# First adjacency of a graph layer in two column halves, its inputs in another order on two queues, and expert ranks from a running count

## What was changed

Weights and the transposed x come first on the sync queue, then, once the weights are there, columns 0 to 511 of the first adjacency in four pieces, the transposed x and x of batch 1, the biases, and columns 512 to 1,023; x of batch 0 comes by ScalarE's queue. The third x and the next adjacency are issued when the second piece of the right half has landed. Degrees and their roots are computed for each half by itself, and the aggregation of batch 0 is split by source blocks, so that blocks 0 to 3 need the left half's degrees alone for the first half of the targets. The weights are centred in two halves in two PSUM banks, the first projections go to six banks, and five matmuls on ones run on TensorE at the start. In step 1 a projection stands ahead of the first aggregation block. For the ranks, VectorE sums the picks along the token blocks by a scan, and TensorE takes three matmuls in place of 16; before the last batch's aggregation ends, the ranks of the batch before it stand three blocks later. Several further lines only rename or renumber semaphores.

```diff
-        picked = sb("picked", [P, T, NE], BF16)
+
+        picked = sb("picked", [P, NE, T], BF16)
+        picked_upto = sb("picked_upto", [P, NE, T], BF16)
+        not_first = sb("not_first", [P, NE, T], BF16)
...
-        first_proj_ps = [*bank[4:6], *bank[2:4]]
-        w_centred_ps = bank[7][:, 0:GN + GP]
+        first_proj_ps = [*bank[4:6], *bank[2:4], *bank[0:2]]
+        second_proj_ps = first_proj_ps[0:4]
+
+        deg_0_rows_ps, deg_0_ps = [bank[6][:, 0:P], bank[7][:, 0:P]], [bank[6][:, P:2 * P], bank[7][:, P:2 * P]]
+        W_HALF = (GN + GP) // 2
+        w_centred_ps = [bank[7][:, 0:W_HALF], bank[6][:, 0:W_HALF]]
...
+            def load_adj_half(h):
+
+
+                for q in range(QT):
+                    part = [a.rearrange("p (c n) -> p c n", c=T)[:, 2 * q:2 * q + 2, h * N // 2:(h + 1) * N // 2]
+                            for a in (adj_sb[:, 0, :], adj_t[0, :, :])]
+                    sp.dma_start(part[0], part[1]).then_inc(adj_0_loaded[h][q], 16)
...
             sp.dma_start(w_raw[:, 0:GN + NE], weights).then_inc(w_loaded, 16)
-            load_rows(0, 0)
             load_turned(0, 0)
+            sp.wait_ge(w_loaded, 16)
+            load_adj_half(0)
             load_turned(1, 1)
             load_rows(1, 1)
             for dst, src in ((b_gate_sb, b_gate), (b_router_sb, b_router)):
                 sp.dma_start(dst[:, :], src).then_inc(s_const, 16)
-            load_adj(0, 0)
+            load_adj_half(1)
+
+            sp.wait_ge(adj_0_loaded[1][1], 16)
             load_rows(2, 0)
             load_adj(1, 1)
             step(0, 0, prev=False)
...
+            pool.memset(ones_f[:, :], 1.0).then_inc(ones_ready, 1)
...
-            pool.memset(ones_f[:, :], 1.0)
...
+            pool.affine_select(out=not_first[:, :, :],
+                               in_=ones_bf[:, 0:NE * T].rearrange("p (e t) -> p e t", t=T),
+                               compare_op=ALU.is_gt, fill=0.0, base=0, pattern=[[0, NE], [1, T]], channel_multiplier=0)
...
                 pe.wait_ge(picked_ready, b + 1)
-                flat = picked[:, :, :].rearrange("p t e -> p (t e)")
-                pe.matmul(rank_ps, before[:, :], flat, start=True, stop=False, skip_group_check=True)
-                for s in range(1, T):
-                    pe.matmul(rank_ps[:, s * NE:], ones_bf[:, :], flat[:, 0:(T - s) * NE], start=False,
-                              stop=(s == T - 1), skip_group_check=True)
-                for n in range(len(ends)):
-                    for t in range(ends[n]):
-                        m = pe.matmul(total_ps[:, n * NE:(n + 1) * NE], ones_bf[:, :], picked[:, t, :],
-                                      start=(t == 0), stop=(t == ends[n] - 1), skip_group_check=True)
+                by_token = picked[:, :, :].rearrange("p e t -> p t e")
+                upto = picked_upto[:, :, :].rearrange("p e t -> p t e")
+                rank = rank_ps.rearrange("p (t e) -> p t e", e=NE)
+                pe.matmul(rank, before[:, :], by_token, start=True, stop=False, skip_group_check=True)
+                pe.matmul(rank[:, 1:T, :], ones_bf[:, :], upto[:, 0:T - 1, :], start=False, stop=True,
+                          skip_group_check=True)
+                for n, z in enumerate(ends):
+                    m = pe.matmul(total_ps[:, n * NE:(n + 1) * NE], ones_bf[:, :], picked_upto[:, :, z - 1],
+                                  start=True, stop=True, skip_group_check=True)
                 m.then_inc(ranked, 1)
...
-                to = first_proj_ps if isinstance(b, int) and b == 0 else proj_ps
+                to = (first_proj_ps, second_proj_ps, proj_ps)[min(b, 2) if isinstance(b, int) else 2]
                 for t in tiles:
                     if not isinstance(b, int) or b * T + t >= len(to):
-                        pe.wait_ge(proj_read, T * b + t + 1 - len(to))
+                        pe.wait_ge(proj_read, T * b + t + 1 - min(len(to), 2 if t < 2 else len(to)))
                     pe.matmul(to[t % len(to)][:, 0:GN], x_t_sb[:, par, t * P:(t + 1) * P], w_gnn_sb,
...
-                ranks(b - 1)
                 pe.wait_ge(s_wexp, 16)
                 tile_step(-1, R - 2)
-                aggregate_late(b, par, 1, range(T))
+                aggregate_late(b, par, 1, range(0, 3))
+                ranks(b - 1)
+                aggregate_late(b, par, 1, range(3, T))
...
+            def first_degree_rows(half, chunks):
+
+                for c in chunks:
+                    if c % 2 == 0:
+                        pe.wait_ge(adj_0_loaded[half][c // 2], 16)
+                    for j in range(HALF):
+                        at = c * N + (half * HALF + j) * P
+                        m = pe.matmul(deg_0_rows_ps[half][j * GP:(j + 1) * GP, :], ones_f[:, 0:GP],
+                                      adj_sb[:, 0, at:at + P], start=(c == 0), stop=(c == T - 1), skip_group_check=True)
+                if chunks[-1] == T - 1:
+                    m.then_inc(deg_0_rows_summed, 1)
+
+            def first_degree(half):
+
+                pe.wait_ge(deg_0_rows_ready, half + 1)
+                pe.transpose(deg_0_ps[half], deg_rows[:, half * P:(half + 1) * P], ident[:, :]).then_inc(deg_0_summed, 1)
+
+            def keep_busy(times):
+
+
+                for _ in range(times):
+                    pe.matmul(bank[5][:, 0:P], ones_f[:, :], ones_f[:, :], start=True, stop=True)
 
             def first_step():
 
-                project(0, 0, 0, range(T))
-                project(1, 1, 0, range(0, 1))
-                degree_rows(0, 0, 0, range(0, 4))
-                project(1, 1, 0, range(1, 2))
-                degree_rows(0, 0, 0, range(4, 6))
-                project(1, 1, 0, range(2, 3))
-                degree_rows(0, 0, 0, range(6, T))
-                project(1, 1, 0, range(3, 4))
-                degree(0)
+                pe.wait_ge(ones_ready, 1)
+                keep_busy(5)
+                pe.wait_ge(centring_ready, 1)
+                pe.wait_ge(w_loaded, 16)
+                for h in range(2):
+                    pe.matmul(w_centred_ps[h], centring[:, :], w_raw[:, h * W_HALF:(h + 1) * W_HALF],
+                              start=True, stop=True).then_inc(w_multiplied, 1)
+                pe.wait_ge(pool_const, 1)
+                pe.wait_ge(w_centred, 2)
+                project(0, 0, 0, range(0, 6))
+                first_degree_rows(0, range(T))
+                project(0, 0, 0, range(6, 7))
+                first_degree(0)
+                project(0, 0, 0, range(7, T))
+                project(1, 1, 0, range(0, 4))
+                aggregate(0, 0, 0, range(0, HALF))
+                first_degree_rows(1, range(T))
+                aggregate(0, 0, 1, range(0, 2))
+                first_degree(1)
+                aggregate(0, 0, 1, range(2, HALF))
                 project(1, 1, 0, range(4, T))
-                aggregate(0, 0, 0, range(T))
+                aggregate(0, 0, 0, range(HALF, T))
                 degree_rows(1, 1, 0)
-                aggregate(0, 0, 1, range(0, 1))
+                aggregate(0, 0, 1, range(HALF, HALF + 1))
                 degree(1)
-                aggregate(0, 0, 1, range(1, T))
+                aggregate(0, 0, 1, range(HALF + 1, T))
...
+                if isinstance(b, int) and b == 1:
+                    projected_next(0)
+                    aggregate(b, par, 0, range(0, 1))
+                else:
+                    aggregate(b, par, 0, range(0, 1))
+                    projected_next(0)
                 aggregate(b, par, 0, range(1, 3))
                 projected_next(1)
...
-            pe.wait_ge(centring_ready, 1)
-            pe.wait_ge(w_loaded, 16)
-            pe.matmul(w_centred_ps, centring[:, :], w_raw[:, :], start=True, stop=True).then_inc(w_multiplied, 1)
-            pe.wait_ge(pool_const, 1)
-            pe.wait_ge(w_centred, 1)
...
+                act.dma_start(x1[:, 0:TD], x[0, :, :]).then_inc(x_loaded[0], 16)
 
                 act.wait_ge(centring_ready, 1)
                 act.activation(warm[:, :], centring[:, 0:1], ACT.Copy)
-                act.wait_ge(w_multiplied, 1)
-                act.activation(w_centred_sb[:, :], w_centred_ps, ACT.Copy).then_inc(w_centred, 1)
+                for h in range(2):
+                    act.wait_ge(w_multiplied, h + 1)
+                    act.activation(w_centred_sb[:, h * W_HALF:(h + 1) * W_HALF], w_centred_ps[h], ACT.Copy
+                                   ).then_inc(w_centred, 1)
                 project_evac(0, 0, range(T))
...
+            def first_degree(half):
+
+                dve.wait_ge(deg_0_rows_summed, half + 1)
+                dve.tensor_copy(deg_rows[:, half * P:(half + 1) * P], deg_0_rows_ps[half]).then_inc(deg_0_rows_ready, 1)
+                fresh()
+                dve.wait_ge(deg_0_summed, half + 1)
+                sl = slice(half * HALF, (half + 1) * HALF)
+                v, y, n, bits = under_root[:, DEG, sl], roots[:, 1, DEG, sl], newton[:, sl], halved_bits[:, sl]
```

(58 more changed lines are left out.)

## The computation

```python
def gnn(x, adj):                       # x is layer-normed: (8, 1024, 128); adj: (8, 1024, 1024)
    norm = (adj.sum(-1) + 1e-6) ** -0.5            # degrees
    f_hom = adj @ ((x @ theta) * norm[..., None]) * norm[..., None]
    gate = sigmoid(x @ W_t + b_t)
    return elu(gate * f_hom + (1 - gate) * (x @ W_h))

def ffn(x):                            # x is layer-normed
    top, idx = top_k(x @ Wg.T + bg, 2)
    p = softmax(top)
    return sum(p_k * (relu(x @ W1[e_k].T + b1[e_k]) @ W2[e_k].T + b2[e_k]) for k in (0, 1))

x = x + gnn(layernorm(x), adj)
x = x + ffn(layernorm(x))
```

## Baseline

| | before |
| --- | --- |
| median of 3 runs | 499.89 us (498.94 to 501.22) |
| the profiled execution's own time | 496.74 us |
| its span | 495.0 us |
| TensorE matmul busy | 472.6 us (95%) |
| VectorE busy | 339.5 us (69%) |
| ScalarE busy | 267.2 us (54%) |
| GpSimd busy | 266.7 us (54%) |
| chain that ended last, TensorE's share | 82% |
| one evacuation of a projected tile (L863) | 576 ns |
| TensorE busy, 0 to 4, 4 to 8, 8 to 12 us | 0.54, 1.19, 3.96 us |
| TensorE busy from 26 to 60, 60 to 150 us | 33.75, 90.00 us |
| moved by the DMA engines from 8 to 32 us | 412 to 428 GB/s |

### Profiler output for the unedited kernel

How to read it: one execution, slowest core, us unless ns; L and a number is a source line. 1 busy time by engine, 2 the same in 40 slices (tenths; PEclk the granted TensorE clock), 3 DMA queues, 4 the chain that set the end, 5 groups by cost and what they waited for, 6 DMA issues and landing times.

```text
span 495.0 us, 15204 instructions
## 1 busy us (share of the span) xinstructions
PE 472.6 (95%) x4271; PEld 428.9 (87%) x4272; DVE 339.5 (69%) x1522; ACT 267.2 (54%) x806; POOL 266.7 (54%) x293
## 2 busy tenths in 40 slices
PE   4999999999999999989999999999999999999990
PEld 2379787879787888989999999999999999999990
DVE  4457697979797888977766675545555546777785
ACT  3433464747474647456566555555555556555650
POOL 3000007576666757577767777777545444545451
PEclk9999999999999999999999999999999999999996
DMA  8966589997878671396867877878777789899996
GB/s 298 421 281 243 225 306 352 361 377 289 280 282 303 222 285 49 111 306 188 239 206 227 250 223 212 254 234 242 213 207 204 222 255 309 263 305 322 322 327 242
DMA packets 70926, 129.42 MB, mean 261 GB/s; under 512 B 10480, under 2 KB 38896, under 8 KB 66656
## 3 DMA queue, kind: packets, MB, share of 16 engines
q1 hardware_dynamic: 58800, 106.11, 66.6%
q0 software_dynamic: 8416, 17.38, 9.6%
q10 hardware_dynamic: 3664, 5.37, 3.0%
HBM read 97.87 MB, written 22.56 MB: 243 GB/s over the span
## 4 chain that ended last, share of the span: by engine, by line
PE 82%; DMA 6%; DVE 6%; issue 3%; SPq 2%; POOL 1%; ACT 0%; DVEq 0%; POOLq 0%; ACTq 0%
PE bank L803 22%; PE bank L817 22%; PE bank L658 19%; PE bank L645 6%; PE bank L623 5%; PE bank L793 3%; DMA adj_sb<-in_adj_t 3%; PE bank L571 1%; DMA expert_out<-adj_sb 1%; POOL expert_out L542 1%; DMA adj_sb<-routed 1%; PE bank L682 1%; DMA adj_sb<-expert_out 1%; PE bank L579 1%; DVE top_at L1246 0%
## 5 line engine op out<-in xcount | busy, mean ns | idle before, releaser
L520 POOL DMA_INDIRECT routed<-payload,slot x128 | 132.1, 1032 | 128.6 <-DVE slot L1297 78.4
L542 POOL DMA_INDIRECT expert_out<-adj_sb x135 | 130.5, 967 | 90.0 <-ACT adj_sb L940 61.7
L803 PE MATMUL bank<-w_sb,adj_sb 128*128 x1080 | 143.6, 276 | 0.5 <-issue 0.4
L817 PE MATMUL bank<-adj_sb 128*128 128x128 f32 x1080 | 142.7, 275 | 0.0
L803 PEld LDWEIGHTS bank<-w_sb,adj_sb 128*128 128x128 f32 x1080 | 131.3, 192 | 1.7 <-issue 0.9
L817 PEld LDWEIGHTS bank<-adj_sb 128*128 128x128 f32 x1080 | 131.4, 192 | 0.0
L658 PEld LDWEIGHTS bank<-proj_sb,adj_sb 128*128 128x128 f32 x960 | 115.5, 192 | 14.9 <-issue 2.9
L658 PE MATMUL bank<-proj_sb,adj_sb 128*128 128x128 f32 x960 | 119.1, 276 | 0.3 <-DVE proj_sb L1181 0.3
L1518 DVE TENSOR_SCALAR adj_sb<-bank,adj_sb 128x128 f32<-128x128 f32 x270 | 82.2, 346 | 53.8 <-PE bank L817 51.4
L940 ACT ACTIVATE adj_sb<-adj_sb 128x128 f32<-128x128 f32 x135 | 54.2, 402 | 109.4 <-DVE adj_sb L1507 107.3
L946 ACT ACTIVATE adj_sb<-bank,adj_sb 128x128 f32<-128x128 f32 x270 | 82.0, 353 | 0.2 <-PE bank L817 0.2
(11 more groups left out here) (139 smaller groups left out, 368.6 us busy)
## 6 DMA issues: line engine op xcount, KB each, us to landing
adj_sb<-in_w1b_t SPq DMA_DIRECT2D x135, 258.0 KB
adj_sb<-in_adj_t SPq DMA_DIRECT2D x32, 1024.0 KB, 7.2
adj_sb<-routed SPq DMA_DIRECT2D x135, 65.0 KB
adj_sb<-expert_out SPq DMA_DIRECT2D x14, 512.0 KB, 6.3
x<-in_x SPq DMA_DIRECT2D x8, 512.0 KB
x_t_sb<-in_x_t SPq DMA_DIRECT2D x8, 512.0 KB, 6.1
x<-z_sb SPq DMA_DIRECT2D x8, 512.0 KB, 4.6
out<-x ACTq DMA_DIRECT2D x7, 512.0 KB
```

Source lines behind the costliest of these rows:

```text
L520: pool.indirect_dma_start(routed[:, :], bass.IndirectOffsetOnAxis(ap=slot[:, par, k, t:t + 1], axis=0), payload[:, par, k, t, :], None).th ...
L542: pool.indirect_dma_start(expert_out[:, :], bass.IndirectOffsetOnAxis(ap=dest[:, s:s + 1], axis=0), y_out[:, s, :], None).then_inc(returne ...
L803: m = pe.matmul(bank[6 + (c + 1) % 2][:, 0:D], h_t[:, (c + 1) % 2, j * P:(j + 1) * P], w2_sb[:, cols(col + j * D, D)], start=(j == 0), sto ...
L817: m = pe.matmul(bank[2 * (c % 2) + half][:, j * P:(j + 1) * P], w1[:, (c + 1) % R, n * P:(n + 1) * P], rt_t[:, (c + 1) % 2, :], start=True ...
```

## Expected

TensorE was taken to bound the kernel. First step 3.8 us, ranks 3.1 and wait on picks 1.4 made 8.3 us, less 1.3 for losses: 7 us gained, 492.9 us predicted, between 489.5 and 496.5.

## Measured

Faster: a run takes 0.5% less time than it did.

| | before | after |
| --- | --- | --- |
| median | 499.89 us (6 runs, 498.94 to 501.22) | 497.19 us (6 runs, 496.26 to 498.92) |
| ratio to before, 95% interval | | 0.995 (0.9925 to 0.9974) |
| the profiled execution's own time | 496.74 us | 498.92 us |
| its span | 495.0 us | 497.1 us |
| TensorE matmul busy | 472.6 us | 474.4 us |

The kernel became faster by 2.7 us. The forecast was 7 us.

What follows compares the result with a forecast made beforehand.

Steps and rivals of the forecast that it cites:

- TensorE bounds the kernel, and a lead from the first step shortens the whole: Whole kernel: TensorE hardly idles from its first aggregation until the tail, so time gained in the first step shortens the whole.
- The transposed x near 6 us and six projections until 10 us: First step: the transposed x, second on its queue, arrives near 6 us instead of 8.04; six projections run to about 10.
- The first aggregation at 18 us: First step: batch 0's evacuations hold batch 1's projections until about 18 us, where aggregation starts, instead of 26.72 us.
- The rest of the first step, 3.8 us gained: First step: four projections and 2.3 us of right-half degree rows remain after 18 us; equivalent end 22.9 instead of 26.7 us.
- The ranks, 3.1 us from 112 matmuls and 1.4 us from the wait: Ranks: 112 fewer small matmuls at 0.028 us save 3.1 us; moving the second last batch's ranks covers 1.4 of 1.6 us.
- VectorE's slack would vanish in step 1, part of the 1.3 us taken off: Step 1: batch 1's roots and scaling finish just as aggregation wants them; with a longer VectorE chain and slower loads, 1.3 us.
- The strongest way to lose, batch 1's adjacency 9 us late: Loads: strided halves and the wait before the third x delay batch 1's adjacency some 9 us, TensorE stands still, 502 us.

## Looking back

### Why the prediction was wrong

**The outcome and its main cause.** The change made the kernel faster by 2.7 us (499.89 to 497.19 us, ratio 0.995, interval 0.9925 to 0.9974); 7 us were forecast, and the measured time lies above the range of 489.5 to 496.5. The main cause that an edit could take away is the place of one load; the ranks, worth 2.1 us in place of 4.5, are the second. The change issues x of batch 0 on ScalarE's queue at 0.80 us, at the same moment as the weights on the sync queue, and the weights then take 4.7 us to land in place of 2.5. Centring starts at 5.65 us and not at 3.46, and the first aggregation at 20.47 us. With x moved to the sync queue, third behind weights and transposed x, and all else as changed, centring starts at 3.44 us, the first aggregation at 18.24 us, and the kernel takes 494.83 us (ratio to before 0.9885, interval 0.9867 to 0.9904): twice the gain.

**TensorE bounds the kernel, and a lead from the first step shortens the whole: right for the move of x, not shown for every lead.** The move of x won 2.2 us at the first aggregation and 2.4 us in the median. The first step's changes alone gave 498.63 against 500.18 us, but in that trace the degrees of batch 2 were turned at 57.70 us, against 57.92 and 58.45 us in two traces of the kernel before, so most of those 1.5 us can't be followed there.

**The transposed x near 6 us and six projections until 10 us: wrong, and this is the step that failed.** The projections need two things, the transposed x and the centred weights. The forecast moved the first and said nothing of the second, as if centring stayed at 3.46 us whatever x on a second queue does to the weights. Projections began at 7.86 us, 0.18 us earlier than before. They did not wait for the transposed x, but they also ran slowly: each pass took 0.64 us until 12.47 us and 0.32 us from then on, so six projections needed 6.4 us in place of 3.9 and ended at 14.27 us, not near 10. The profile's row of the granted clock reads 1.00 throughout, but this trace records no clock ahead of 12.51 us, where the full level of 2.4 GHz begins; the doubled spacing before it is what the lower level, 1.2 GHz, would give. The five matmuls on ones ran from 1.05 to 3.55 us, and then TensorE stood idle for 2.1 us for the weights. That this wait made the passes slow is not shown: with x on the sync queue there was no such wait, and one trace had fast passes from the start, the other slow ones until 10.26 us.

**The first aggregation at 18 us: wrong by 2.5 us, right once the weights were on time.** In the changed kernel TensorE ran without a pause from the late projections over the degree rows of the left half (14.20 to 16.15 us) and the next projections to the aggregation at 20.47 us. With x on the sync queue it started at 18.24 us, and in a second trace of that first step, with passes as slow as in the changed kernel (6.39 us), at 18.56 us: the weights on time were enough. The slow passes matter only beside late weights. There they cost up to about 1.6 us, an estimate: the last quarter of the left half landed at 13.85 us and its degree rows take 0.65 us, which would end them at 14.5 us and not 16.15. What held the aggregation with the weights on time was x itself, 11.2 us from its landing (7.02 and 7.34 us) by way of its roots and the copies out of PSUM, the path that the forecast had in mind. Putting the load of x off was no cure: with x on ScalarE's queue but issued at 3.38 us, after the weights, centring started at 3.49 us, but x landed at 8.77 us and its roots released the evacuations at 13.79 us; the aggregation started at 20.00 us and the kernel took 497.42 us (500.69 for the kernel before beside it).

**The rest of the first step, 3.8 us gained: right in its parts, wrong in its start.** The four blocks of aggregation took 3.6 us, the right half's degree rows 1.9 us (2.3 forecast), the adjacency of batch 1 was in time. The start is 2.5 us late; 3.8 less 2.5 leaves 1.3 us, and the step alone gained 1.5 us.

**The ranks, 3.1 us from 112 matmuls and 1.4 us from the wait: the mechanism right, the size wrong.** One batch's ranks went from 0.42 to 0.24 us, 0.18 us saved and not 0.36, as three matmuls with stepped operands start 0.05 to 0.1 us apart where the 16 started 0.03 apart. The wait of 1.6 us on the picks became two, of 1.0 us together (0.8 with the ranks changed alone), where 0.2 was forecast. With the ranks changed alone the kernel took 498.12 against 500.18 us: 2.1 us for a forecast of 4.5. These missing 2.4 us are more than the 1.9 that still separate 494.83 us, with x on the sync queue, from the forecast of 492.9, which had 1.3 us taken off for unknown losses.

**VectorE's slack would vanish in step 1, part of the 1.3 us taken off: seen at another place, with no measured cost.** The forecast named the roots and scaling of batch 1, and TensorE waited only 0.2 us for them. The degree rows of batch 1 are now summed 2 us later (copied at 39.78 us, before at 37.79), VectorE's chain from there reached the copy for batch 2 at 57.58 us, and TensorE waited 1.1 us for it. That was nearly the whole lead of that trace: the aggregation block just ahead of the wait started at 55.88 us, in the kernel before at 57.03, and the degrees of batch 2 were turned at 58.06 us, before at 57.92. With that copy moved ahead of the statistics, on top of x on the sync queue, the wait was gone and the time the same, 494.95 against 494.83 us. A rearrangement of the degree rows in the first step did not help either (497.24 us).

**The strongest way to lose, batch 1's adjacency 9 us late: did not happen.** TensorE never waited for it in the changed kernel.

**What one trace hid.** The profiled execution of before, 496.74 us, lies below every one of its timed runs (498.94 to 501.22, and 498.03 at the lowest later on). A second one took 502.03 us and had a wait of 2.18 us for the adjacency of batch 4 that the first lacks; the changed kernel's 1.8 us at that place would otherwise have passed for its fault. What the rest of the difference between the two traces is made of was not followed up.

### What to carry to other kernels

When a load is moved to a second queue to make it earlier, ask first which loads it will share the DMA engines with: here 196 KB of weights, which everything else waited for, landed 2.2 us later. An engine that waits for two inputs gains nothing from the earlier arrival of one, so forecast the time of both. And take the count of small instructions at the spacing that is left when they are few and stepped, not at the one they had in a dense row.

### What the runs showed of the hardware that was not expected

- 512 KB issued on a second queue at the same moment stretched the landing of 196 KB from 2.5 to 4.7 us (4.8 and 4.9 us in two more traces of kernels that do the same), and between 2.1 and 2.7 us only 5 to 10 GB/s moved (5 to 19 in the other two). Why so little moved is not shown; issued at 3.38 us, once the weights had landed, x took 5.4 us on the same queue.
- The moment when TensorE's passes go from 0.64 to 0.32 us differs between two traces of the same kernel, after the same work: at 10.73 and at 13.30 us in the kernel before. Of the two kernels with x on the sync queue, whose first step is the same, one ran its first twelve projection passes, from 5.34 us, in 4.11 us, and the other kept to 0.64 us a pass from 5.65 until 10.26 us. The Trainium skill, page "TensorE: Matmul & The Clock Gate", section "Part 1: The HAM clock gate", says that the same kernel shows different numbers of slow matmuls from run to run; these traces agree.
- A bf16 matmul of 64 columns took 193 ns with its moving operand in a row and 273 ns with it stepped by 8 elements.
